# Microscaled FFN on one core: each tile's second rescale a tile earlier, its widening between two Silus, some evictions ahead of the exponents

## What was changed

- In the loop, VectorE's `scale_down` of a tile moves from the start of the loop's round p + 3 to round p + 2, between the last `gate` and the maxima. Units that are no tile stay.
- ScalarE's `widen` of a tile moves from behind the third Silu to between the second and the third.
- SyncE's `turn` of a tile is issued a round earlier, behind the other transfers of the round. The loads of x for the late mixings are issued three tiles later, and `load_down(1)` ahead of the first turn.
- For tiles 0 to 3, the two evictions of mixed values come ahead of `scales` (the exponents). In the last round both pending widenings come ahead of `scales`.

```diff
@@ sync @@
             load_down(0)
+            load_down(1)
             turn(AT["w", 0])
-            load_down(1)
...
             for p in range(HEAD + 2, LASTP + 1):
-                turn(p - 3)
+                if not is_tile(p - 3):
+                    turn(p - 3)
...
                     for m in range(EARLY, BUNCHES):
-                        if t == max(BUNCH * m - 12, 2 * m - 6):
+                        if t == BUNCH * m - 9:
                             load_x(m)
+                if is_tile(p - 2) and p < LASTP:
+                    turn(p - 2)
@@ scalar @@
                     silu(t, 1)
+                    if is_tile(p - 2) and p < LASTP:
+                        widen(p - 2)
                     silu(t, 2)
-                widen(p - 2)
-                scales(p)
-                if kind == "t" and t < 4:
+                if not is_tile(p - 2) or p == LASTP:
+                    widen(p - 2)
+                if t < 4:
                     for i in range(2):
                         evict_mixed(2 * BUNCH + 2 * t + i)
+                if p == LASTP:
+                    widen(p - 1)
+                scales(p)
...
-            widen(LASTP - 1)
@@ vector @@
             for p in range(HEAD + 2, LASTP + 1):
                 kind, t = UNITS[p]
-                if p - 3 >= HEAD:
+                if p - 3 >= HEAD and not is_tile(p - 3):
                     scale_down(p - 3)
...
                     gate(t, 2)
+                    if is_tile(p - 2) and p < LASTP:
+                        scale_down(p - 2)
                     maxima(p, XG, span(p)[1])
```

## What the kernel has to compute

```python
h = gelu(cond @ W0 + b0); h = gelu(h @ W1 + b1)
att = softmax(h @ W2 + b2)                       # 128 x 8
c = einsum('boi,bih->boh', einsum('bk,koi->boi', att, weight), x) + (att @ bias_k)[:, :, None]

def mx_qdq(v):                                   # groups of 32 along the last axis
    scale = exp2(floor(log2(max|v| of the group)) - 7)
    q = round v/scale to 3 mantissa bits, 4 exponent bits
    return q * scale

g = mx_qdq(c) @ mx_qdq(w_gate).T                 # 512 -> 1376
u = mx_qdq(c) @ mx_qdq(w_up).T
out = x + mx_qdq(silu(g) * u) @ mx_qdq(w_down).T # 1376 -> 512
```

## Baseline

| what | before |
|---|---|
| time, median of 3 runs | 302.54 us (302.34 to 305.02) |
| the profiled execution: time / span | 301.25 us / 299.1 us |
| TensorE busy | 255.9 us (86%) |
| VectorE busy | 247.7 us (83%) |
| ScalarE busy | 198.6 us (66%) |
| GpSimd busy | 162.4 us (54%) |
| TensorE busy from 150 to 190 us / from 190 to 230 us | 39.79 us / 39.59 us of 40 |
| VectorE busy in the same stretches | 34.19 us / 32.94 us |
| ScalarE busy in the same stretches | 28.67 us / 29.25 us |
| granted TensorE clock, every stretch | 1.00 |

### Profiler output for the unedited kernel

How to read it: one execution, slowest core, us unless ns; L and a number is a source line. 1 busy time by engine, 2 the same in 40 slices (tenths; PEclk the granted TensorE clock), 3 DMA queues, 4 the chain that set the end, 5 groups by cost and what they waited for, 6 DMA issues and landing times. The chain is left out here.

```text
span 299.1 us, 4242 instructions
## 1 busy us (share of the span) xinstructions
PE 255.9 (86%) x1444; PEld 122.1 (41%) x1444; DVE 247.7 (83%) x280; ACT 198.6 (66%) x338; POOL 162.4 (54%) x104
## 2 busy tenths in 40 slices
PE   3452327799799999899999999999999999989993
PEld 2350023344344444344444444444444444434431
DVE  5799799878898888787888788878886888888782
ACT  2667899468766666568666766676667666656500
POOL 1798585344557566646466646664666466633300
PEclk9999999999999999999999999999999999999999
DMA  7999999992499769958996799679788787673367
GB/s 240 353 280 225 223 276 207 216 324 48 85 207 256 134 115 203 270 102 130 213 243 103 142 173 269 102 136 217 168 166 138 129 145 136 102 136 68 83 115 240
DMA packets 90574, 53.23 MB, mean 178 GB/s; under 512 B 77464, under 2 KB 77978, under 8 KB 90458
## 3 DMA queue, kind: packets, MB, share of 16 engines
q1 hardware_dynamic: 86516, 46.48, 70.2%
q0 software_dynamic: 3456, 6.29, 14.9%
q10 hardware_dynamic: 582, 0.20, 0.3%
HBM read 25.57 MB, written 14.68 MB: 135 GB/s over the span
## 5 line engine op out<-in xcount | busy, mean ns | idle before, releaser
L910 PE MATMUL G<-wT,QT 128*128 128x512 bf16 x336 | 118.7, 357 | 5.4 <-DMA QT<-q 4.5
L910 PE MATMUL U<-wT,QT 128*128 128x512 bf16 x336 | 118.3, 357 | 0.0
L322 POOL TENSOR_TENSOR S<-S,inv 128x1376 f32<-128x1376 f32 (+1 forms) x33 | 84.7, 2568 | 11.7 <-DVE q L724 10.2
L762 DVE TENSOR_TENSOR S<-S,U 128x512 f32<-128x512 f32 (+1 forms) x96 | 60.4, 631 | 35.2 <-ACT S L581 35.2
L581 ACT ACTIVATE S<-G 128x512 f32<-128x512 f32 (+1 forms) x96 | 52.5, 552 | 50.0 <-PE U L910 50.0
L532 ACT ACTIVATE q<-q 128x1888 bf16<-128x1888 fp8e4 (+1 forms) x33 | 56.2, 1704 | 0.0
L709 DVE TENSOR_REDUCE am<-S 128x43 f32<-128x1376 f32 (+1 forms) x34 | 55.3, 1626 | 1.1
L910 PEld LDWEIGHTS G<-wT,QT 128*128 128x128 bf16 x336 | 32.8, 98 | 45.9 <-DVE S L762 7.0
L910 PEld LDWEIGHTS U<-wT,QT 128*128 128x128 bf16 x336 | 32.8, 98 | 32.3
L322 POOL TENSOR_TENSOR S<-stage,inv 128x512 f32<-128x512 f32 x16 | 16.6, 1038 | 47.9 <-DVE q L724 47.9
L751 DVE TENSOR_TENSOR q<-q,sc 128x1888 bf16<-128x1888 bf16 (+2 forms) x34 | 37.6, 1107 | 1.6 <-ACT q L532 1.5
(11 more groups left out here) (120 smaller groups left out, 242.6 us busy)
## 6 DMA issues: line engine op xcount, KB each, us to landing
X<-in_x_dram SPq DMA_DIRECT2D x32, 256.0 KB, 5.6
out_dram<-yo POOLq DMA_DIRECT2D x24, 256.0 KB, 4.1
stage<-in_L_ffn_w_down_dram SPq DMA_DIRECT2D x4, 688.0 KB, 8.0
yo<-in_x_dram SPq DMA_DIRECT2D x8, 256.0 KB, 3.4
out_dram<-yo SPq DMA_DIRECT2D x8, 256.0 KB, 2.6
stage<-in_L_ffn_w_gate_dram SPq DMA_DIRECT2D x3, 512.0 KB, 5.1
stage<-in_L_ffn_w_up_dram SPq DMA_DIRECT2D x3, 512.0 KB, 6.5
S<-in_L_ffn_w_gate_dram SPq DMA_DIRECT2D x1, 512.0 KB, 8.5
```

Source lines behind the costliest of these rows:

```text
L322: return eng.tensor_tensor(groups(scaled(p, g0, g1)), groups(values(p, g0, g1)), inv[:, p % 3, g0:g1].unsqueeze(2).broadcast_to([P, g1 - g ...
L762: dve.tensor_tensor(hidden(t, s), hidden(t, s), U[s][:, 0:SLICES[s]], ALU.mult).then_inc(mul_r, 1)
L910: last = pe.matmul(bank[:, 0:w], xk, wT[:, m * DC + k, OFF[s]:OFF[s] + w], start=(k == 0), stop=(k == DC - 1))
```

## Expected

The prediction took a ScalarE-VectorE ring, about 8.1 us against TensorE's 7.02 us a tile, to bound the loop. 24 - 4 - 1 + 2 - 1.5 = about +19.5 us gave 322 us, range 312 to 330.

## On the chip

Change in run time: +5.2%.

| what | before | after |
|---|---|---|
| time, median | 302.44 us (6 runs, 301.94 to 305.02) | 318.95 us (6 runs, 315.54 to 320.33) |
| ratio after / before, 95% interval | | 1.052 (1.046 to 1.058) |
| the profiled execution: time / span | 301.25 / 299.1 us | 318.47 / 316.3 us |
| TensorE busy, 150 to 190 us | 39.79 of 40 us | 36.53 of 40 us |
| one plain tile's round, exponents to exponents | 7.02 us | 7.62 us |

A forecast was written before the change was run, and what follows sets the result against it.

The forecast's parts named there:

- the ring: Tile loop: exponents, Silus, last gate product, maxima, next exponents; with widening and rescale about 8.1 us, about 24 us over tiles 4 to 27.
- The slack: ScalarE's waits for TensorE ahead of the second and third Silu, 1.13 and 0.60 us, taken as 1.73 us to spare.
- 1 us less in the mixing tiles: Mixing tiles in the loop: TensorE already takes longer there, so another 1 us or so comes off the loss.
- 4 us of waits for turned tiles: In the loop, the slower pace swallows TensorE's waits for turned tiles, taking some 4 us off the loss.
- 2 us in tiles 0 to 3: The first tiles of the loop add perhaps 2 us.
- Nothing in tiles 28 to 31: The shorter units of these last tiles should about fit, so no loss was counted there.
- 1.5 us back in the tail: After the loop: last widening no longer follows the exponents and the rescale's 1.55 us wait goes, about -1.5 us.

## Review

### Why the prediction was right, and where it missed

The change makes the kernel slower because it puts two instructions into a ring between ScalarE and VectorE, and the ring becomes longer than TensorE's work on a tile. TensorE needs 7.02 us a tile, the ring with both takes 7.62 us. With the loop's moves alone, nothing else of the change, the kernel took 323.8 us and the same 7.62 us a round. With everything but those moves it took 297.8 us and 7.02 us a round. With all in place and the rescale cut from 1.05 to 0.61 us from start to start (it left 864 of its 1888 columns out), the round fell from 7.62 to 7.17 us. Behind this stands that each engine runs its list in order, as the traces here show: ScalarE issues the exponents, waits until VectorE's maxima are there, and only then takes the next Silu. The Trainium skill says so outright in "PSUM — Partial Sum Buffer", under "Engine vs sequencer instructions": the queues of ScalarE, VectorE and GpSimd are strict FIFO. The trace agrees: while ScalarE idles 3.14 us ahead of the exponents, nothing from behind them in its list moves up.

The prediction said 322 us with a range of 312 to 330, and 318.95 us was measured. Its terms, one by one (tiles 4 to 27 are the 24 rounds from the exponents of tile 3 to those of tile 27):

- Ring of 8.1 us, 1.0 us over TensorE, for 24 us in tiles 4 to 27. The mechanism was right and the size too large: the ring is 7.62 us. The slack had been read off as the printed idle times, 1.13 + 0.60 = 1.73 us. From start to start it was 1.95 us: the first Silu to the second went from 1.73 us to 0.48 us, which frees 1.25, and the second Silu to the next instruction from 1.19 to 0.49, which frees 0.70. The rescale between last gate product and maxima cost 0.93 us net and not 1.1, since the two rows of start times went from 0.55 to 0.43 + 1.05 us. 7.02 - 1.95 + 1.67 + 0.93 is 7.67, against 7.62 measured.
- 1 us less in the mixing tiles, where TensorE has more to do. This step failed, in sign. The mixing rounds went from 8.57 to 9.98 us, 1.41 us each, where plain rounds lost 0.60. Their four evictions stand in ScalarE's list between exponents and third Silu, so they lengthen the ring by 2.36 us, more than the mixing lengthened the round before (1.55 us). TensorE's waits for these evictions rose from 0.8 to 8.6 us.
- 4 us of waits for turned tiles, swallowed by the slower pace. This was too much. Such waits took 4.5 us of TensorE's time before and 6.2 us after, so they were not swallowed. And the 20 plain rounds before averaged 7.07 us, only 0.05 us over 7.02: two of them took 7.55 and 8.25 us, but two rounds early in the loop 6.6 us. About 1 us was there to be gained.
- 2 us in tiles 0 to 3: 2.6 us measured, of which 1.85 us at tile 0. Some 1.5 us of that are two evictions that now stand ahead of the exponents and wait for the mixing: the maxima are done at 59.0 us, the exponents start at 60.6 us.
- Nothing in tiles 28 to 31: 27.42 us before and 27.48 us after from tile 27 to tile 31.
- 1.5 us back in the tail: 1.63 us measured, 16.67 to 15.04 us.

The sum of what was measured: the 20 plain rounds lost 10.5 us (141.4 to 151.9), the 4 mixing rounds 5.6 us (34.3 to 39.9), the first tiles 2.6 us, tiles 28 to 31 0.1 us, and the tail gave 1.6 us back, 17.2 us in the spans of the two profiled executions. The forecast of +19.5 us came close partly because an overrated ring and an overrated relief stood against each other: without the 4 us of relief it would have been 23.5. That part is luck.

The two moves do not weigh the same, and they do not add up. Beside the kernel with everything but the moves (297.8 us, all on one chip), the rescale and its turn moved alone gave 318.8 us, as much as the whole change. The rescale reads what the widening writes, so ahead of the maxima it takes the widening into the ring, wherever that stands: plain rounds were 7.26 us. Mixing rounds were 12.0 us in the profiled execution. How much of that is the fallen clock described below, and how long they were in the shorter executions, is open.

The widening moved alone gave 307.6 us, 9.8 us more, with plain rounds of 7.03 us, so by another way than the ring. The prediction has no term for it. The widening holds back the third Silu and what follows: from the second Silu to the exponents it was 4.82 us in place of 3.86. The evictions of mixed values and the turned tiles come later by that. TensorE's waits for these evictions were 4.0 us in place of 0.8, and each of two rounds became 8.0 us long behind a wait of 0.8 us for a turned tile.

### What to carry to other kernels

Before an instruction is moved earlier, follow the dependences once around the loop, through the in-order lists of all engines, and add the start-to-start times: if the ring exceeds the work of the engine that sets the pace, each microsecond is paid in every round, even with all engines partly idle. Measure the slack from start to start, not by the printed idle times, and look for the odd rounds (here the mixings), where the ring has more guests than in the plain ones. A change with several parts should be split: here the part beside the moves was a gain of 5.3 us hidden under a loss of 20.7. And a move that keeps the ring below the pace is not free for that: the widening's alone cost 9.8 us, as what stood behind it came later for TensorE.

### What the runs showed of the hardware

VectorE's 16-bit rescale (two inputs from SBUF) becomes longer when it begins before GpSimd's multiply has ended. In the kernel whose widening was cut to 1024 of 1888 columns, which lets the rescale begin earlier, 9 such instructions with no more than 0.1 us of overlap took 1.13 us, four with 0.3 us took 1.33, twelve with 0.45 us took 1.45, two with 0.9 us took 1.92 and one with 1.2 us took 2.17. All 28 instructions of the kernel before ran without overlap, and each took 1.13 us. The gate product, which reads one input from PSUM, runs beside GpSimd's multiply at its usual 0.69 us. The Trainium skill describes this in "SBUF — State Buffer", section "SBUF: two separate sides": VectorE and GpSimd share a port pair under an exclusive lock, for a VectorE instruction with two SBUF inputs among others, and whichever starts first has it to its end. The runs agree in direction and nearly in size: the extra 0.32 us goes with 0.45 us of overlap.

TensorE's clock fell to the 1.2 GHz level in the middle of the loop behind 2.20 us of idleness (granted 0.52 over the next 3.5 us, 128x512 matmuls at 0.63 us in place of 0.38), in the kernel with the rescale moved and the widening in its old place. Behind 1.84 us at the same point of the changed kernel it stayed at 1.00. The length of one pause does not decide it: when TensorE had waited 2.39 us for a turned tile in the changed kernel (at 284.9 us), the clock stayed at 1.00 as well. What does is not shown. A wait of some 2 us that looks harmless can therefore cost more behind it.
